# Issuing transfers from a second engine's queue and scaling two norms on GpSimd, in a decoder layer

## What was changed

`aux`, which places the rows of maxima, moves from SyncE to ScalarE, behind the copy that makes them. ScalarE also issues the key images of batches 0 and 1. From batch 2 on, the third parts of queries and keys go to DRAM in one transfer, with a semaphore of their own. The scaling of the second and third norms moves from VectorE to GpSimd, but for the last batch's third norm. The order of every engine and the list of PSUM banks are laid out anew; the diff is cut to the helpers and short pieces of the orders.

```diff
@@ buffers
+def images_out(b):
+
+    return 48 + 32 * (b // 2)
...
-        z_self = [[nc.dram_tensor(f"z_self{b}{j}", [TERMS, P, S], BF16, kind="Internal").ap() for j in range(2)] for b in range(B)]
+        z_self = [nc.dram_tensor(f"z_self{b}", [2, TERMS, P, S], BF16, kind="Internal").ap() for b in range(B)]
-        z_out = [sems(f"z{b}_out", 2) for b in range(2)]
+        z_out, z_third_out = [sems(f"z{b}_out", 2) for b in range(2)], sems("z_third_out", 2)
@@ SyncE
+            def first_image_q(b, part):
+                sp.wait_ge((first_p1, first_p2, first_p3)[part][0], b + 1)
+                sp.dma_start(z_self[b][0].rearrange("s p c -> p s c")[:, Q_SLOTS[part], :],
+                             qk_parts[:, b, 0, part:part + 1, :].to_broadcast([P, SLOTS_OF_PART[part], S])).then_inc(z_out[b][0], 16)
+
             def image(b, j, part):
-                if b < 2:
-                    sp.wait_ge((first_p1, first_p2, first_p3)[part][j], b + 1)
-                else:
-                    sp.wait_ge((p1_done, p2_done, p3_done)[part], b - 1)
+                sp.wait_ge((p1_done, p2_done)[part], b - 1)
                 slots = (Q_SLOTS, K_SLOTS)[j][part]
                 sp.dma_start(z_self[b][j].rearrange("s p c -> p s c")[:, slots, :],
                              qk_parts[:, b % 2, j, part:part + 1, :].to_broadcast([P, SLOTS_OF_PART[part], S])).then_inc(z_out[b % 2][j], 16)
 
+            def image_third(b):
+                sp.wait_ge(p3_done, b - 1)
+                third = z_self[b].rearrange("j s p c -> p (j s) c")[:, Q_SLOTS[2].start:TERMS + K_SLOTS[2].start + 1:TERMS + K_SLOTS[2].start - Q_SLOTS[2].start, :]
+                sp.dma_start(third, qk_parts[:, b % 2, :, 2, :]).then_inc(z_third_out[b % 2], 16)
+
             def load_q(b):
-                sp.wait_ge(z_out[b % 2][0], 48 * (b // 2 + 1))
+                sp.wait_ge(z_out[b % 2][0], images_out(b))
+                if b > 1:
+                    sp.wait_ge(z_third_out[b % 2], 16 * (b // 2))
                 if b >= BUFS:
                     sp.wait_ge(*made(last_exponents(b - BUFS), b - BUFS))
                 for a in range(2):
@@ -369,20 +384,15 @@
                                  z_self[b][0].rearrange("s (r a i) c -> (s r) a i c", r=HD, a=2)[:, a, :, :]).then_inc(q_in[b % BUFS], 16)
 
             def load_k(b):
-                sp.wait_ge(z_out[b % 2][1], 48 * (b // 2 + 1))
+                sp.wait_ge(z_out[b % 2][1], images_out(b))
+                if b > 1:
+                    sp.wait_ge(z_third_out[b % 2], 16 * (b // 2))
                 sp.wait_ge(k_ones, 1)
                 if b >= BUFS:
                     sp.wait_ge(*made(last_exponents(b - BUFS), b - BUFS))
                 for a in range(2):
                     sp.dma_start(k_rows[HALF * a:HALF * a + SROWS, b % BUFS, :, :],
                                  z_self[b][1].rearrange("s (r a i) c -> (s r) a i c", r=HD, a=2)[:, a, :, :]).then_inc(k_in[b % BUFS], 16)
-
-            def aux(b, k):
-                first, n = heads_of(b, k)
-                sp.wait_ge(*taken(f"mT{k}", b))
-                for a in range(2):
-                    sp.dma_start(q_rows[HALF * a + SROWS:HALF * a + SROWS + AROWS, b % BUFS, first:first + n, :],
-                                 max_stage[4 * n * a + n:4 * n * (a + 1), b % 2, k, :]).then_inc(aux_in[b % BUFS][k], 16)
...
             load_wq()
+            load_xT(1)
             load_wk()
             load_rope()
-            load_xT(1)
             load_other_xT()
+            load_cross()
+            load_dense()
+            first_image_q(0, 0)
             load_ctxT()
-            load_cross()
-            image(0, 0, 0)
-            image(0, 1, 0)
-            image(0, 1, 1)
-            image(0, 0, 1)
-            image(0, 0, 2)
+            first_image_q(0, 1)
+            first_image_q(0, 2)
             swap(2)
-            image(0, 1, 2)
-            image(1, 1, 0)
             load_q(0)
-            image(1, 1, 1)
             load_k(0)
-            image(1, 0, 0)
-            image(1, 0, 1)
-            image(1, 1, 2)
+            first_image_q(1, 0)
...
@@ ScalarE
+
+            def first_image_k(b, part):
+                act.wait_ge((first_p1, first_p2, first_p3)[part][1], b + 1)
+                nc.scalar.dma_start(z_self[b][1].rearrange("s p c -> p s c")[:, K_SLOTS[part], :],
+                                    qk_parts[:, b, 1, part:part + 1, :].to_broadcast([P, SLOTS_OF_PART[part], S])).then_inc(z_out[b][1], 16)
 
...
+            def aux(b, k):
+                first, n = heads_of(b, k)
+                act.wait_ge(*taken(f"mT{k}", b))
+                for a in range(2):
+                    nc.scalar.dma_start(q_rows[HALF * a + SROWS:HALF * a + SROWS + AROWS, b % BUFS, first:first + n, :],
+                                        max_stage[4 * n * a + n:4 * n * (a + 1), b % 2, k, :]).then_inc(aux_in[b % BUFS][k], 16)
 
...
             load_first_xT()
             load_wv()
             warm_up()
-            v_copy(0)
             first_part1(0, 0)
+            first_part2(0, 0)
             first_part1(0, 1)
-            first_part2(0, 0)
             first_part2(0, 1)
+            first_image_k(0, 0)
             qk_copy(2)
+            first_image_k(0, 1)
+            first_part1(1, 1)
+            v_copy(3)
+            first_image_k(0, 2)
+            qk_copy(5)
+            first_image_k(1, 0)
             first_part1(1, 0)
-            first_part1(1, 1)
-            qk_copy(5)
-            first_part2(1, 0)
-            v_copy(1)
-            first_part2(1, 1)
-            v_copy(7)
-            v_copy(3)
-            qk_copy(3)
             qk_copy(7)
             qk_copy(4)
+            first_part2(1, 0)
+            qk_copy(3)
+            v_copy(7)
+            first_part2(1, 1)
+            first_image_k(1, 1)
+            v_copy(5)
+            qk_copy(6)
+            first_image_k(1, 2)
             v_copy(2)
+            v_copy(4)
+            v_copy(0)
+            kx_heads()
             maxT(0, 0)
-            qk_copy(6)
-            v_copy(5)
+            aux(0, 0)
+            maxT(0, 1)
+            aux(0, 1)
...
@@ VectorE
-            def normalize2(b):
-                if b == 0:
-                    dve.wait_ge(consts_ready, 1)
-                else:
-                    dve.wait_ge(x2b_done, b)
-                    dve.wait_ge(*made("x2T", b - 1))
-                normalize(1, b, sum2, x2, x2_done)
-
             def residual3(b):
...
-            def normalize3(b):
-                e = last_in_turn(b)
-                if e is not None:
-                    dve.wait_ge(stored[turn(b)], 16 * sum(turn(a) == turn(b) for a in range(b)))
-                normalize(2, b, sum3[:, turn(b), :, :], y[:, turn(b), :, :], y_done)
-
...
@@ GpSimd
+
+            def normalize(n, b, src, out, out_done):
+                k = place_of(n, b)
+                pool.wait_ge(rstd_done[n], b + 1)
+                for t in range(QT):
+                    ins = nc.gpsimd.tensor_scalar(out[:, t, :], src[:, t, :], mean_var[:, k, t, 0:1], rstd[:, k, t:t + 1],
+                                                  ALU.subtract, ALU.mult)
+                ins.then_inc(out_done, 1)
+
+            def normalize2(b):
+                if b == 0:
+                    pool.wait_ge(consts_ready, 1)
+                else:
+                    pool.wait_ge(x2b_done, b)
+                    pool.wait_ge(*made("x2T", b - 1))
+                normalize(1, b, sum2, x2, x2_done)
+
+            def normalize3(b):
+                e = last_in_turn(b)
+                if e is not None:
+                    pool.wait_ge(stored[turn(b)], 16 * sum(turn(a) == turn(b) for a in range(b)))
+                normalize(2, b, sum3[:, turn(b), :, :], y[:, turn(b), :, :], y_done)
 
...
@@ -2034,7 +2043,9 @@
             def part1(b):
                 pool.wait_ge(rope_done, b - 1)
                 for j in range(2):
-                    pool.wait_ge(z_out[b % 2][j], 48 * (b // 2))
+                    pool.wait_ge(z_out[b % 2][j], images_out(b - 2))
+                if b > 3:
+                    pool.wait_ge(z_third_out[b % 2], 16 * (b // 2 - 1))
                 nc.gpsimd.tensor_copy(qk_parts[:, b % 2, :, 0, :], qk_rope[:]).then_inc(p1_done, 1)
 
...
             x2_biased(0)
-            qx_low(4)
+            residual1(5)
+            inverse_std(1, 1)
+            normalize2(1)
+            x2_biased(1)
+            inverse_std(0, 5)
...
```

More of the change, by code:

```diff
@@ L465, in _ @@
-            image(1, 1, 0)
             load_q(0)
-            image(1, 1, 1)
             load_k(0)
-            image(1, 0, 0)
-            image(1, 0, 1)
-            image(1, 1, 2)
+            first_image_q(1, 0)
+            first_image_q(1, 1)
+            first_image_q(1, 2)
             swap(3)
-            image(1, 0, 2)
+            load_q(1)
+            load_k(1)
+            load_x(1)
+            image(2, 0, 1)
+            swap(4)
+            image_third(2)
             image(2, 1, 0)
```

(444 more changed lines are left out.)

484 lines of the change are left out of this document (175 added, 309 removed), and 44 rows, old and new, of the table USES.

## What the kernel has to compute

```python
def layer(x, ctx, mask):                    # x (8, 256, 128), ctx (8, 64, 128)
    q, k, v = heads(x @ Wq + bq), heads(x @ Wk + bk), heads(x @ Wv + bv)
    q, k = rotary(q), rotary(k)
    x = layernorm(x + softmax(q @ k.T / sqrt(8)) @ v)
    qx, kx, vx = heads(x @ wq.T + bqx), heads(ctx @ wk.T + bkx), heads(ctx @ wv.T + bvx)
    x = layernorm(x + (softmax(qx @ kx.T / sqrt(8) + mask * -1e9) @ vx) @ dense.T + bd)
    return layernorm(x + relu(x @ W1 + b1) @ W2 + b2)
```

## Baseline

| what | value |
|---|---|
| median of 3 runs | 241.68 us (240.01 to 244.28) |
| profiled execution: own time, span | 243.5 us, 241.7 us |
| busy: PE, DVE, ACT, POOL | 202.0 (84%), 169.3 (70%), 130.0 (54%), 105.7 us (44%) |
| PE busy in 20 to 40, 40 to 60, 60 to 80, 80 to 100 us | 14.30, 14.99, 16.16, 16.49 us |
| its granted clock there | 0.74, 0.74, 0.81, 0.67 |
| PE busy in 160 to 180, 180 to 200 us, clock | 19.09, 19.58 us, 1.00 |
| chain that ended last: PE, DMA, SyncE's queue, ACT, DVE | 47%, 20%, 17%, 5%, 4% |
| of it, issues of the maxima (L384), query images' loads | 3.7%, 7.5% |

### One profiled run, no edit

The page is one execution under the profiler, slowest core; times in us unless marked ns, Lnnn a source line. Parts: engine busy times, 40 slices in busy tenths (PEclk is TensorE's granted clock), DMA queues, the critical chain, the costliest instruction groups (busy, mean ns, idle before and its releaser), DMA issues.

```text
span 241.7 us, 5554 instructions
## 1 busy us (share of the span) xinstructions
PE 202.0 (84%) x1858; PEld 137.0 (57%) x1858; DVE 169.3 (70%) x355; ACT 130.0 (54%) x227; POOL 105.7 (44%) x149
## 2 busy tenths in 40 slices
PE   8876576596697949994887997998999999799992
PEld 5564243243244425543655756766576979687891
DVE  1997978857769885687556996997256457656655
ACT  2551228717529455547665922597984663356450
POOL 9687972974835895020231211340242451212323
PEclk9997769569679795599999999999999999999998
DMA  6986933937359174059554222130220234100011
GB/s 199 351 228 162 212 98 94 249 120 188 123 143 321 31 178 125 2 160 270 180 146 102 66 73 60 55 100 15 81 73 22 75 101 138 41 5 24 0 46 43
DMA packets 28418, 28.42 MB, mean 118 GB/s; under 512 B 5855, under 2 KB 23775, under 8 KB 28391
## 3 DMA queue, kind: packets, MB, share of 16 engines
q1 hardware_dynamic: 28102, 27.74, 40.2%
q10 hardware_dynamic: 288, 0.33, 0.4%
HBM read 14.72 MB, written 11.27 MB: 108 GB/s over the span
## 4 chain that ended last, share of the span: by engine, by line
PE 47%; DMA 20%; SPq 17%; ACT 5%; issue 5%; DVE 4%; POOL 1%; POOLq 0%; ACTq 0%; DVEq 0%
PE banks L692 9%; DMA q_rows<-z_self 8%; PE banks L837 4%; PE banks L652 4%; PE banks L848 4%; PE banks L751 4%; SPq L384 4%; SPq L421 3%; PE banks L676 3%; DMA cross_sb<-cross 3%; PE banks L754 3%; DMA kx_diag<-z_kx 3%; SPq L360 3%; PE banks L775 3%; DVE max_parts L1534 2%
## 5 line engine op out<-in xcount | busy, mean ns | idle before, releaser
L1534 DVE TENSOR_REDUCE max_parts<-banks 128x4 f32<-128x1024 f32 x64 | 76.1, 1219 | 25.2 <-PE banks L652 24.6
L1228 ACT ACTIVATE probs<-banks 128x1024 f32<-128x1024 f32 x64 | 62.4, 1030 | 16.5 <-PE banks L676 16.5
L1965 POOL TENSOR_TENSOR rstd<-mean_var,minus_half 128x2 f32<-128x2 f32 x23 | 16.0, 699 | 62.7 <-DVE mean_var L1568 62.6
L652 PE MATMUL banks<-k_rows,q_rows 48*128 48x256 bf16 x256 | 25.7, 299 | 17.5 <-DMA q_rows<-z_self 8.5
L692 PE MATMUL banks<-probs,v_ones 128*32 128x256 f32 x512 | 36.2, 433 | 0.1
L676 PE MATMUL banks<-q_rows,k_rows 51*128 51x256 bf16 x256 | 23.9, 289 | 5.9 <-DMA q_rows<-max_stage 2.7
L652 PEld LDWEIGHTS banks<-k_rows,q_rows 48*128 48x128 bf16 x256 | 10.0, 98 | 31.7 <-issue 20.3
L1529 DVE TENSOR_REDUCE maxx_parts<-banks 128x16 f32<-128x1024 f32 x16 | 19.2, 1217 | 9.2 <-PE banks L754 9.2
L692 PEld LDWEIGHTS banks<-probs,v_ones 128*32 128x32 f32 x512 | 17.3, 121 | 14.5 <-issue 7.4
L1271 ACT ACTIVATE probsx<-banks 128x1024 f32<-128x1024 f32 x16 | 16.2, 1027 | 8.7 <-PE banks L776 8.7
L676 PEld LDWEIGHTS banks<-q_rows,k_rows 51*128 51x128 bf16 x256 | 10.3, 97 | 17.1 <-issue 11.3
(11 more groups left out here) (125 smaller groups left out, 381.5 us busy)
## 6 DMA issues: line engine op xcount, KB each, us to landing
z_self<-qk_parts SPq DMA_DIRECT2D x16, 192.0 KB, 3.1
q_rows<-z_self SPq DMA_DIRECT2D x16, 192.0 KB, 3.8
k_rows<-z_self SPq DMA_DIRECT2D x16, 192.0 KB, 3.6
qx_slots<-z_qx SPq DMA_DIRECT2D x8, 384.0 KB, 3.4
z_self<-qk_parts SPq DMA_DIRECT2D x16, 128.0 KB, 3.5
z_qx<-qx_parts SPq DMA_DIRECT2D x8, 256.0 KB, 2.5
qk_swapped<-qk SPq DMA_DIRECT2D x12, 128.0 KB, 2.8
z_self<-qk_parts SPq DMA_DIRECT2D x16, 64.0 KB, 1.9
```

Source lines behind the costliest of these rows:

```text
L652: mm = pe.matmul(score(use, b)[:, (2 * a + e) * S:(2 * a + e + 1) * S], q_rows[rows, b % BUFS, 2 * g + e, t * P:(t + 1) * P], k_rows[rows, ...
L1228: ins = nc.scalar.activation(probs[:, g, e:HQ:2, :, :].rearrange("p a t s -> p a (t s)"), score(use, b).rearrange("p (a c) -> p a c", a=2) ...
L1534: ins = nc.vector.tensor_reduce(out, score(use, b).rearrange("p (a e k) -> p a e k", a=2, k=S), AX.X, ALU.max)
```

## Timing with the edit

The edit saved 6.1% of the run time.

The changed kernel took 226.94 us (median of 4 runs, 224.32 to 228.13), beside 242.98 us for the kernel before on the same chip: a ratio of 0.9386, 95% interval 0.9218 to 0.9554. The profiled execution took 227.1 us, span 224.9 us. That is faster than the range that was given.

A forecast was written before the change was run, and what follows sets the result against it. First half: nothing saturated, TensorE's waits end on transfers in SyncE's in-order queue; later half: TensorE bounds. 241.7 - 7 (transfers) - 2 (clock) + 3 (ScalarE) - 1 (norms), about 235 us; predicted 235.5 us, range 229 to 243.

The forecast's parts named there:

- Half of the transfers' waits gone, 7 us: TensorE's first-half waits for query images, key images and maxima's rows: about half of 15.1 us would go, 7 us.
- The wait in SyncE's queue taken as the whole cause: SyncE's in-order queue spends 26.2 us waiting for staged maxima, holding images behind; the change takes those waits out.
- The clock, 2 us: TensorE, less often idle, would get its clock sooner, winning 2 us more.
- 3 us lost on ScalarE: ScalarE takes on 18 issues of maxima, about 13 us, and six key images; 3 us charged for late exponentials.
- The danger named: In-order ScalarE's waits or issues hold exponentials, delaying TensorE more than transfers gain: 247 us; slower by over 2%, chance 0.15.
- 1 us won by the norms: Late half, bounded by TensorE: moving 30 norm operations, about 13 us, from VectorE to GpSimd wins 1 us.
- The key images beside the query images: First key images go out beside the query images; counted within the 7 us of transfer waits gone.

## Looking back

### Why the prediction was right in its direction and wrong in its size

**The main cause.** The 16 us come from two parts that need each other: the transfer of the maxima's rows, taken out of SyncE's in-order queue and issued by ScalarE, and the new orders of all engines with their banks. With the maxima on ScalarE alone, in the old orders, the kernel took 240.4 us against 241.1 before (ratio 0.994). With the new orders, but the maxima on SyncE and the norms on VectorE, it took 238.5 us (0.979). With the new orders and the maxima on ScalarE, the norms still on VectorE, it took 229.4 us (0.946), and the changed kernel 226.9 us (0.939). With only the maxima put back on SyncE it took 234.4 us (0.974). TensorE's idle time fell by 12.0 us (39.7 to 27.7) and its busy time by 4.8. The gain lies ahead of the last batch's maxima, which came 17.1 us earlier, with 75 us behind them in both kernels.

**The step that failed.** The prediction priced the transfers taken out of SyncE's queue and gave the new orders no term of gain. Its terms for idle time come to 5 us (7 won on transfers, 1 on norms, 3 lost on ScalarE), where 12.0 were measured, and its clock term to 2 us, where 4.8 were. The runs show that the maxima on ScalarE alone bring 0.6%, the new orders alone 2.1%, and both together 5.4%.

**Half of the transfers' waits gone, 7 us: too small.** The prediction halved the 15.1 us that TensorE waited for query images, key images and rows of maxima. They fell by 9.8 us, to 5.3. It left out the cross-attention's loads, 6.9 us of waits in the same queue, which went to none on the list, and the waits for exponentials, 4.3 us before and 1.0 after at the score matmuls. Against these, waits for VectorE's maxima at the maxima's matmuls rose from 0.2 us to 3.8: with the transfers out of the way TensorE waited for VectorE more often. VectorE's share of the chain that ended last rose from 4% to 13%.

**The wait in SyncE's queue taken as the whole cause: wrong.** The prediction let the gain follow from freeing that queue of 26.2 us of waits. With that alone done, in the old orders, the gain was 0.6%. In a trace of that kernel (an execution of 243.3 us) TensorE's waits for queries fell from 8.5 to 2.1 us, but those for the rows of maxima rose from 2.7 to 6.2. Its idle time fell by 5.4 us, and its busy time rose by 4.5, at a clock of 0.60 from 30 to 60 us where it had been 0.75. Giving SyncE the new list as well, with the old orders of the others, made it 247.4 us: batch 6's keys then stood behind cross queries that GpSimd finished only at 117.6 us, and TensorE stood 6.1 us. The prediction spoke of the new orders only as a danger; without them most of the gain is not there. Why the old orders leave so little of it is shown no further than by these waits.

The Trainium skill's page "DMA: Bandwidth & Descriptors", section "Issuing engines are not separate DMA queues", says that a second issuing engine saves no more than the time of the issues. The runs agree: the 18 issues take about 13 us of SyncE's queue, and moving them gave 1.5 us or so in the old orders and 8 us in the new ones. What moved with them is the wait in front of each: with the new orders and SyncE issuing, its queue waited 12.2 us for the staged maxima. How much of the 8 us is wait and how much is issue was not separated.

**The clock, 2 us: too small, and its reason not shown.** Busy time fell by 4.8 us for the same matmuls. Before, the granted clock was 0.75 to 0.82 in the stretches from 30 to 120 us and 1.00 from 120 to 150; after, it was 0.94 from 60 to 90 us and 1.00 from 90 to 150. Every execution after had a higher mean clock (0.933 to 0.951) than any of 28 executions before (0.861 to 0.920). What a level costs is seen in the chain of the kernel before (start, us, what), 32 matmuls of the probabilities with the values, once at 1.2 and once at 2.4 GHz:

```profile
47.36 3.57 PE banks L692 x32
...
70.07 1.86 PE banks L692 x32
```

The clock was 0.50 from 47 to 50 us and 1.00 from 70 to 72. With the maxima back on SyncE it was 0.94 and 0.95 in the two stretches around a wait of 4.0 us, where the changed kernel has 1.00. It is not won everywhere: from 30 to 60 us it was 0.66 after and 0.75 before. Nor did it follow from less idle time alone, as the prediction had it: in the trace with only the maxima moved TensorE was idle 5.4 us less and had the lower clock, and over ten executions of that kernel the mean clock was 0.883 to 0.928, near that of the kernel before.

**3 us lost on ScalarE: wrong.** ScalarE's busy time stayed at 130 us, and the waits for exponentials fell. A pair of issues takes 1.49 us there, about what it took on SyncE, but ScalarE had been idle for 112 us of the span, and most issues went into such time: after seven of the nine pairs its next idle time ended on TensorE, and only after two on the issues, 1.56 and 1.35 us. The danger named, ScalarE holding the exponentials, was put at 247 us (241.7 + 13 - 7 is 247.7) and did not happen.

**1 us won by the norms: not decided.** With the norms back on VectorE the kernel took 229.4 us, its interval inside the changed kernel's. The scaling starts on GpSimd at 123.9 us, when 13.6 us of the gain had been made, and from the last maxima to the end the time did not change (75.0 and 75.3 us).

**The key images beside the query images: little.** With these and the third parts as before, the kernel took 228.2 us. The first query load left at 15.98 us in the changed kernel, later than the 14.15 before.

So the direction was right, and so was the place, the first half of the span, for 13.6 us of the gain. The sum of 7 us should have been 16.8. Which engine's new order carries most was not tried; the banks tie TensorE, VectorE and ScalarE together, and only SyncE's list was exchanged by itself.

### What to carry to other kernels

A wait taken out of an in-order queue is worth what the limiting engine then no longer waits for, and that can be little: here waits for queries became waits for the rows of maxima. Before giving such a move a price, look which of that engine's waits end on the loads behind it, and what it would wait for next. An issue order is good for one order of producers, so a list taken over without the others' can cost more than the old one. And where the matmul clock is below its full level for a third of the span, less idle time can pay twice, but need not: here idle time fell by 12.0 us with 4.8 us less busy time in one trace, and by 5.4 us with 4.5 us more in another.

### What the runs showed of the hardware that was not expected

GpSimd's scaling of 128 elements by two values per partition took 798 ns (794 to 802 over 30), longer than its addition of two tensors of 256 elements, 728 to 730 ns; VectorE took 400 to 459 ns for the same scaling in the means of its groups. The Trainium skill's "GPSIMD Engine Reference", section "Engine selection", has GpSimd about twice as slow as VectorE for two inputs and says that "1-input is roughly line-rate". Here the operation with one tensor is slower by 1.9 times than on VectorE before (798 against 416 in the mean), and per element twice as slow as GpSimd's own with two tensors (6.2 against 2.9 ns, at 128 and at 256 elements); the measurement decides.
